# A fused transformer layer: affine on VectorE, squares an iteration ahead, and the first feed-forward batch inside the last attention iterations

## What was changed

Five things are changed:

- The affine step of the first normalisation (`hf`, from the transposed `xh`) moves from ScalarE, at the end of an iteration, to VectorE in the next one, between two row maxima. The cast to `hT` now stands behind one more maximum.
- The squares for the RMS norm are computed one iteration earlier, between two other exponentials, and the load of `X` is issued at the head of the iteration.
- On ScalarE the second exponential stands between the halves of a stack copy. On TensorE the last mix of a batch moves behind the second pair of scores, and the copy of its result moves with it. GpSimd lowers the first half of `tok` before it adds the second.
- The banks of `USES` for the output projection and for the transposed `xh` are exchanged.
- In the last two attention iterations: the normalisation of feed-forward batch 0 starts in the last but one, those of batches 1 and 2 run in the last, all four parts of batch 0's first product and its Gelus stand there too (using `s1` alone), and the second half of the row maxima is transposed earlier. What stood between the loops for this goes.

The diff, cut to its core:

```diff
-        def ff_bank(m):
-
-            return (s1, s2)[m // 4][:, m // 2 % 2, m % 2, :]
+        def ff_bank(n, m):
+
+            return (s1, s1 if isinstance(n, int) and n == 0 else s2)[m // 4][:, m // 2 % 2, m % 2, :]
...
-                (2, -2, by(x2_ready, 1, 1)), (1, 3, by(h_f, 1, 1))]
+                (1, -2, by(x2_ready, 1, 1)), (2, 3, by(h_f, 1, 1))]
         (U_STK1, U_MT1, U_AB, U_QK, U_MT0, U_V, U_STK0, U_WO, U_XT) = (
             (0, 1, 2, 3), 4, 5, (6, 7), 8, 9, (10, 11, 12, 13), 14, 15)
-
-        x2_bank0 = s1[:, 0].rearrange("p t n -> p (t n)")
...
+                if live(b) and live(b + 4):
+                    wait(sp, x_loaded[par], (hb + 2) * 16)
+                    load_x(b + 4, par)
                 put_mixed(b - 1, 1 - par, 1)
...
-                if last(b):
+                if last(b + 1):
                     rstd2(0)
+                if last(b):
+                    h2_lower(0, 0)
+                    rstd2(1)
...
                 if last(b):
-
-                    h2_lower(0, 0)
-                if last(b):
-                    rstd2(1)
+                    g_lower(0, 0, 0)
+                    g_lower(0, 0, 1)
+                    h2_lower(1, 1)
+                    rstd2(2)
+                    g_lower(0, 0, 2)
+                    g_lower(0, 0, 3)
 
...
             pipeline(pool, iteration)
-            h2_lower(1, 1)
             scale_mixed(NB - 2)
-            g_lower(0, 0, 0)
             on_lower(NB - 2)
-            g_lower(0, 0, 1)
+            h2_lower(2, 0)
             scale_mixed(NB - 1)
-            g_lower(0, 0, 2)
-            g_lower(0, 0, 3)
             feed_forward(pool, ff_iteration)
 
 
...
-            def stack(n, par, u, t):
-
-                if live(n):
-                    for h in range(2):
+            def stack(n, par, u, t, half=None):
+
...
+            def square(n, loaded, count):
+
+                if live(n):
+                    wait(act, loaded, count)
+                    wait(act, rin_ready, n)
+                    for t in range(NT):
+                        q = nc.scalar.activation(sq_junk[:, t, :], X[:, bass.ds(n * NT + t, 1), :].rearrange("p o n -> p (o n)"),
+                                                 ACT.Square, scale=1.0 / float(np.sqrt(D)), accum_out=ss[:, t:t + 1])
+                    q.then_inc(squared, 1)
...
                 exp(b, 0)
+                if last(b):
+                    maxima_row(b, 1)
+                    affine2(0, mb[2])
+                stack(s, 1 - par, 1, 0, 0)
+                exp(b, 1)
+                stack(s, 1 - par, 1, 0, 1)
                 mix_out(b - 1, 1 - par, 3)
-                stack(s, 1 - par, 1, 0)
-                exp(b, 1)
                 stack(s, 1 - par, 1, 1)
...
+                if last(b + 1):
+                    maxima_row(b, 1)
+                if first(b):
+                    square(0, x_loaded[0], 16)
...
                 exp(b, 2)
-                maxima_row(b, 1)
+                if not (last(b) or last(b + 1)):
+                    maxima_row(b, 1)
                 on_upper(b - 2)
-                if last(b):
-                    affine2(0, x2_bank0)
                 exp(b, 3)
                 mix_out(b, par, 0)
+                if last(b):
+                    act.wait_ge(summed, 2 * NB)
+                    act.wait_ge(tok_ready, 2 * NB)
+                square(b + 4, x_loaded[par], (hb + 3) * 16)
...
                 exp(b, 4)
                 maxima_row(s, 0)
+                if last(b):
+                    gelu(0, 0)
+                    gelu(0, 1)
                 hi(f, 1)
...
                 exp(b, 5)
                 mix_out(b, par, 1)
+                if last(b):
+                    affine2(1, mb[1])
                 stack(f, par, 0, 0)
                 exp(b, 6)
+                if last(b):
+                    gelu(0, 2)
                 stack(f, par, 0, 1)
                 exp(b, 7)
                 mix_out(b, par, 2)
                 if last(b):
-                    act.wait_ge(summed, 2 * NB)
-                    act.wait_ge(tok_ready, 2 * NB)
-                if live(l):
-                    wait(act, xt_done, l + 1)
-                    wait(act, hT_ready, l)
-                    for k in range(KD):
-                        a = nc.scalar.activation(hf[:, k, :], bank(U_XT)[:, k * SEQ:(k + 1) * SEQ], ACT.Identity,
-                                                 bias=aff[:, 1, k, bass.ds(l, 1)], scale=aff[:, 0, k, bass.ds(l, 1)])
-                    a.then_inc(h_f, 1)
+                    gelu(0, 3)
...
             pipeline(act, iteration)
-            affine2(1, mb[1])
             mix_out(NB - 1, 1, 3)
             on_upper(NB - 2)
-            gelu(0, 0)
-            gelu(0, 1)
-            gelu(0, 2)
-            gelu(0, 3)
+            affine2(2, mb[1])
             feed_forward(act, ff_iteration)
...
                 f, s, l = b + 2, b + 1, b + 3
                 maxima(s, 0)
                 if live(f):
+                    wait(dve, xt_done, f + 1)
+                    wait(dve, hT_ready, f)
+                    for k in range(KD):
+                        a = v.tensor_scalar(hf[:, k, :], bank(U_XT)[:, k * SEQ:(k + 1) * SEQ], aff[:, 0, k, bass.ds(f, 1)],
+                                            aff[:, 1, k, bass.ds(f, 1)], ALU.mult, ALU.add)
+                    a.then_inc(h_f, 1)
+                maxima(s, 1)
+                if live(f):
 
                     wait(dve, h_f, f + 1)
                     wait(dve, v_done, f - 1)
                     v.tensor_copy(hT[:, par, 0], hf[:]).then_inc(h_hi, 1)
-                if last(b):
+                if last(b + 1):
                     norm2(0)
-                maxima(s, 1)
+                if last(b):
+                    h2_upper(0, 0)
+                    norm2(1)
                 maxima(s, 2)
...
                 maxima(s, 7)
-                residual(b - 2)
+                if last(b):
+                    dve.wait_ge(s2_done, 8 * (NB - 1))
+                    g_upper(0, 0, 0)
+                    g_upper(0, 0, 1)
+                    h2_upper(1, 1)
+                    norm2(2)
+                    g_upper(0, 0, 2)
+                residual(b - 2, mb[2] if last(b) else None)
+                if last(b):
+                    g_upper(0, 0, 3)
...
                 def attend(p):
                     scores(b, par, p)
                     scores_for_max(s, odd, p)
-                    if p == 0:
+                    if p == 1:
                         mix(b - 1, odd, 3)
-                    elif p % 2 == 0:
+                    elif p and p % 2 == 0:
                         mix(b, par, p // 2 - 1)
-                    if last(b) and p >= 5 and p < 7:
-                        pe.wait_ge(pool_setup, 4)
-                        ff1(0, 0, p - 5)
 
                 attend(0)
+                if last(b):
+                    maxima_t(b, b, 1)
                 stack(b, s, 1, 0)
                 attend(1)
                 stack(b, s, 1, 1)
-                if last(b):
-                    x2_t(0, x2_bank0)
+                if last(b + 1):
+                    maxima_t(b, b, 1)
                 attend(2)
-                maxima_t(b, b, 1)
+                if not (last(b) or last(b + 1)):
+                    maxima_t(b, b, 1)
+                if last(b):
+                    pe.wait_ge(pool_setup, 4)
+                    ff1(0, 0, 0)
                 rows_ab(b, l)
                 project_qk(b, f, par, 0)
                 attend(3)
+                if last(b):
+                    ff1(0, 0, 1)
                 project_qk(b, f, par, 1)
                 attend(4)
+                if last(b):
+                    x2_t(1, mb[1])
                 maxima_t(b, s, 0)
                 project_v(b, s, odd)
                 attend(5)
+                if last(b):
+                    ff1(0, 0, 2)
                 stack(b, f, 0, 0)
                 attend(6)
+                if last(b):
+                    ff1(0, 0, 3)
                 stack(b, f, 0, 1)
                 attend(7)
-                project_out(b, b - 2)
+                project_out(b, b - 2, mb[2] if last(b) else None)
                 x_t(b, l)
-                if last(b):
-                    x2_t(1, mb[1])
+                if last(b + 1):
+                    pe.wait_ge(mrow_ready, 2 * NB - 1)
+                    x2_t(0, mb[2])
...
-                    wait(pe, gelued, 4 * (n - 1) + i + 1)
+                    if isinstance(n, int) and n < 2:
+                        if n == 0 and i == 0:
+                            pe.wait_ge(maxed, 8 * NB)
+                        if n == 1 and i >= 2:
+                            pe.wait_ge(exped, 8 * NB)
+                        else:
+                            wait(pe, gelued, i - 1 + 4 * n)
+                    else:
+                        wait(pe, gelued, 4 * (n - 1) + i + 1)
                     for m in (2 * i, 2 * i + 1):
                         for k in range(KD):
```

(66 more changed lines are left out.)

## What the kernel has to compute

```python
def _L0_cond_ref(x, c, w_proj, b_proj, rms_weight):
    cq, wq = _activation_quant(c), _weight_quant(w_proj)
    scale, shift = jnp.split(jnp.einsum('btc,dc->btd', cq, wq) + b_proj, 2, axis=-1)
    return _rmsnorm(x, rms_weight) * (1.0 + scale) + shift

def _L1_cond_ref(x, cond, ...):
    h = _ada_norm(x, cond, ln1_g, ln1_b, ada1_w, ada1_b)
    q, k, v = (_split_heads(h @ w + b) for w, b in ((wq, bq), (wk, bk), (wv, bv)))
    q, k = _apply_rotary(q, sin, cos), _apply_rotary(k, sin, cos)
    attn = softmax(q @ k.T / sqrt(16), over keys)
    x = x + (attn @ v, heads joined) @ wo + bo
    h = _ada_norm(x, cond, ln2_g, ln2_b, ada2_w, ada2_b)
    return x + gelu(h @ ff_w1 + ff_b1) @ ff_w2 + ff_b2
```

## Where the time went without the edit

| what | value |
|---|---|
| time, median of 3 runs | 617.5 us (617.46 to 619.82) |
| the profiled execution: time, span | 619.01 us, 617.2 us |
| PE busy | 553.4 us (90%) |
| DVE busy | 402.1 us (65%) |
| ACT busy | 375.2 us (61%) |
| POOL busy | 361.1 us (59%) |
| mean granted TensorE clock | 0.958 |

### Profiler output for the unedited kernel

How to read it: one execution, slowest core, us unless ns; L and a number is a source line. 1 busy time by engine, 2 the same in 40 slices (tenths; PEclk the granted TensorE clock), 3 DMA queues, 4 the chain that set the end, 5 groups by cost and what they waited for, 6 DMA issues and landing times.

```text
span 617.2 us, 15256 instructions
## 1 busy us (share of the span) xinstructions
PE 553.4 (90%) x5469; PEld 452.8 (73%) x5469; DVE 402.1 (65%) x684; ACT 375.2 (61%) x698; POOL 361.1 (59%) x451
## 2 busy tenths in 40 slices
PE   4458899899999999999999998786999999999997
PEld 4236666676677667667766765466999999999997
DVE  6566787788778778777877865524434565665541
ACT  5133677888897888889788877543343343333331
POOL 3363655557555755755575562326777777767764
PEclk9985699999999999999999998876999999999999
DMA  8300011122112112211211211111000000000011
GB/s 272 122 1 1 3 37 54 56 82 79 53 59 72 58 48 80 78 48 58 71 53 54 72 56 43 48 55 53 19 18 19 35 17 17 22 29 17 17 36 35
DMA packets 34894, 31.55 MB, mean 51 GB/s; under 512 B 7266, under 2 KB 33522, under 8 KB 34852
## 3 DMA queue, kind: packets, MB, share of 16 engines
q1 hardware_dynamic: 34852, 30.99, 15.5%
HBM read 17.61 MB, written 12.85 MB: 49 GB/s over the span
## 4 chain that ended last, share of the span: by engine, by line
PE 75%; ACT 7%; DVE 6%; issue 6%; POOL 4%; DMA 1%; SPq 0%; DVEq 0%; ACTq 0%; POOLq 0%
PE mb L984 32%; PE s L984 25%; PE po L984 10%; ACT prob L573 4%; PE mb L1073 3%; ACT stk L596 2%; PE mb L1083 2%; DVE nmax L817 2%; POOL qk L457 1%; PE mb L1138 1%; DMA prob<-in_ada 1%; DVE rot L828 1%; PE mb L1187 1%; DVE rot L826 1%; POOL tok L494 1%
## 5 line engine op out<-in xcount | busy, mean ns | idle before, releaser
L817 DVE TENSOR_REDUCE nmax<-s 128x4 f32<-128x1024 f32 x128 | 156.0, 1219 | 43.8 <-PE s L984 43.7
L573 ACT ACTIVATE prob<-s 128x1024 f32<-128x1024 f32 x128 | 132.5, 1035 | 26.7 <-PE s L984 26.2
L984 PE MATMUL s<-stk 64*128 64x256 f32 x1024 | 107.3, 319 | 15.7 <-ACT prob L573 12.0
L984 PE MATMUL s<-hT,tok 128*128 128x256 f32 x768 | 106.9, 290 | 3.2 <-ACT qk L639 3.2
L984 PEld LDWEIGHTS s<-stk 64*128 64x128 f32 x1024 | 74.6, 194 | 43.5 <-issue 16.0
L984 PE MATMUL mb<-w,stk 128*128 128x256 f32 x768 | 101.9, 282 | 2.1 <-POOL stk L534 2.1
L984 PEld LDWEIGHTS s<-hT,tok 128*128 128x128 f32 x768 | 99.3, 196 | 4.4 <-issue 4.4
L984 PEld LDWEIGHTS mb<-w,stk 128*128 128x128 f32 x768 | 96.2, 190 | 2.6 <-POOL stk L534 2.6
L984 PE MATMUL mb<-wqkv,hT 128*128 128x512 f32 (+1 forms) x384 | 80.2, 351 | 0.0
L596 ACT CAST stk<-mb 128x512 fp32r<-128x512 f32 x128 | 69.2, 597 | 17.4 <-PE mb L1073 16.6
L984 PE MATMUL po<-prob,val 128*32 128x256 f32 x1024 | 70.7, 395 | 0.0
(11 more groups left out here) (137 smaller groups left out, 821.1 us busy)
## 6 DMA issues: line engine op xcount, KB each, us to landing
mixed<-oT SPq DMA_DIRECT2D x32, 256.0 KB, 2.2
X<-in_x SPq DMA_DIRECT2D x16, 256.0 KB, 3.5
on<-mixed SPq DMA_DIRECT2D x32, 128.0 KB
rbc<-rsums SPq DMA_DIRECT2D x32, 128.0 KB
out<-rot SPq DMA_DIRECT2D x16, 256.0 KB, 2.1
prob<-in_ada SPq DMA_DIRECT2D x2, 512.0 KB, 5.8
oT<-in_w SPq DMA_DIRECT2D x1, 1024.0 KB, 9.3
w_raw<-in_w SPq DMA_DIRECT2D x1, 1024.0 KB, 7.3
```

The costliest lines, as they stand in the source:

```text
L573: nc.scalar.activation(prob[:, (p // 2) % 2, 2 * (p % 2):2 * (p % 2) + 2].rearrange("p j t n -> p (j t n)"), s2[:].rearrange("p j t n -> p ...
L817: v.tensor_reduce(dst[:, 8 * u:8 * u + 2, :, i:i + 1], s1[:], AX.X, ALU.max, negate=True).then_inc(maxed, 1)
L984: return nc.tensor.matmul(o, lhs, rhs, start=start, stop=stop, skip_group_check=True)
```

## Timing with the edit

Slower: a run takes 8.3% more time than it did.

| kernel | median, us | ratio to the kernel before | 95% interval |
|---|---|---|---|
| before | 618.15 | 1 | |
| changed | 669.37 | 1.0826 | 1.0796 to 1.0856 |

The changed kernel is 51 us slower. First the page of the changed kernel, whose span is 667.4 us: busy time, share of the span, and number of instructions of each engine; the last row is the granted TensorE clock in tenths, in 40 slices of the span.

The account below looks back on a forecast made before the run. TensorE was taken to set the pace in steady iterations, ScalarE in the last. From 617.5 us, 5 us (steady iterations) and 9 us (turn) were subtracted for about 603 us, 8 times in 10 between 595 and 611.

Parts of the forecast that it names:

- 5 us from the steady iterations: Steady iterations: removing the affine from ScalarE and dealing stack copies anew removes about half of TensorE's 12.6 us waits, 5 us.
- 9 us from the turn to the feed-forward batches: From 369 to 430 us: batch 0's work moved earlier fills TensorE's gaps, returning 9 of about 11 us excess idle time.
- the affine on ScalarE holds up exponentials: Steady iterations: the affine stood right ahead of ScalarE's first exponential; TensorE's waits for exponentials were 8.2 us.
- the waits for ScalarE that the forecast wanted to halve: TensorE's waits in some thirteen steady iterations: 8.2 us for exponentials, 3.0 us stack copies, 1.4 us before transposes.
- The forecast's strongest way to a slower time: Steady iterations: late hT cast and busier VectorE cost 10 us, table loads eat the turn's gain; about 625 us, slower 0.07.
- The exchange of banks: Output projection and transposed xh swap banks; counted as nothing, like the squares and the early load.
- the low clock staying: Turn to the feed-forward batches: TensorE's clock, 0.91, 0.72 and 0.73 before, probably stays low there.
- four more table loads as forecast: Last iteration: Gelus among exponentials make ScalarE load its table about four times more, some 5 us at 1.28 us each.

## Looking back

### Why the prediction was right and wrong

The change made the kernel 8.26% slower (669.37 against 618.15 us); the forecast was 603 us, faster. Its sum had two terms, 5 us from the steady iterations and 9 us from the turn to the feed-forward batches. The first has the wrong sign and the larger error by far; the second came out near its number, but by another way.

1. The steady iterations were forecast to gain 5 us, because ScalarE loses the affine and TensorE had waited for ScalarE. Between iterations 0 and 12 they lost 43.7 us, 32.2 us of it in waits of TensorE and 11.4 us in products at a lower clock, with 3.4 us more up to iteration 0 and 11.7 us more from iteration 12 to the last one. The step that failed: only the engine that gives work away was read, not the queues that the work moves into. The main cause is two new orders in the queues. On VectorE the affine stands behind the first maximum and the cast to hT (the normalised input of the projections) behind the second, so GpSimd, which goes through its queue in order, lowers hT late, and behind it come the bias, onf (the divided mixed values) and rin (the inverse root by which VectorE scales X); in one iteration of the trace VectorE then waits 2.18 us for rin (0.66 us before), and TensorE 2.37 us for the maximum behind that. On GpSimd the lowering of the first half of tok (the parts of queries and keys), which waits for ScalarE, stands ahead of the second addition; ScalarE's second cast, and the exponential queued behind it, come late, and TensorE waits 1.77 us. With both orders put back the kernel takes 630.69 us, 38.7 us less; with only GpSimd's put back 658.67 us, with only the cast's 660.75 us.

2. The Trainium skill, PSUM — Partial Sum Buffer, Engine vs sequencer instructions, states that the queues of ScalarE, VectorE and GpSimd are strictly first in, first out. The trace agrees: rin's squares were done at 207.44 us, an iteration ahead, yet rin started at 230.68 us, behind onf. And with rin alone moved to the head of GpSimd's iteration the waits for maxima from 90 to 369 us fell from 23.4 to 0.5 us and the kernel took 649.72 us, 19.7 us less.

3. The rest of the loss comes through rin too, from the affine's own place on VectorE. With both orders put back 13.5 us over the kernel before remain. Moving rin ahead as well gave 618.07 us (ratio to before 0.9993 to 1.0032), and putting the affine back on ScalarE instead gave 622.31 us: 12.6 and 8.4 us below 630.69 us, and in both VectorE no longer waits for rin from 90 to 369 us.

4. Even then the forecast gain of 5 us is not there. With both orders put back and rin ahead, the twelve iterations take 260.3 us against 257.6 us before. The forecast was right that the affine on ScalarE holds up exponentials: with both orders put back, TensorE waits 5.8 us for them from 90 to 369 us with the affine on VectorE (6.0 us with rin ahead), and 12.3 us with it on ScalarE. But the waits for stack copies grew from 3.0 to 7.3 us, on whichever engine the affine stood, so the waits for ScalarE that the forecast wanted to halve, 12.6 us, are 13.3 us. Whether the new places of the copies and of the last mix or the exchange of banks lengthened them no run separates.

5. The forecast's strongest way to a slower time had the right place and the wrong victim. It named the late cast, but priced a wait of the query/key projection, 0.8 us in an iteration, for 625 us in all (617.5 us and its 10 us make 627.5 us). The projection hardly waits: its weight loads name hT for 0.6 us in the whole execution. What stood behind hT in GpSimd's queue was not followed, and the interleave on GpSimd was not priced at all.

6. The exchange of banks was counted as nothing. It is not: with the affine on VectorE, both orders put back and rin ahead, putting the banks back costs 36.3 us (654.36 against 618.07 us), since a stack copy's bank is then held until VectorE has read it. With the exchange TensorE waits 0.7 us in eleven iterations for a stack copy, 7.3 us in all. Whether that wait is lost time no run separates.

7. The second term, the turn to the feed-forward batches, was to give back 9 us of TensorE's idle time, with the low clock staying. From the start of the last iteration to the end the kernel gained 8.6 us, with four more table loads as forecast; but the idle time fell by 1.7 us only (13.6 to 11.9 us), and 6.9 us went with the clock: nearly the same products took 204.8 us at 1.00 instead of 211.7 us at 0.95. That the number was near is luck: the step that failed is the clock, taken to stay low, and the idle time, taken to go. The longest wait of TensorE in that part fell from 3.2 to 1.8 us; that this kept the clock up was not tried by itself. And some of the work had moved into the last iteration but one: counted from the output projection just ahead of that iteration, the gain is 5.65 us, and 6.1 us in the kernel with both orders put back and rin ahead.

So the turn gained some 6 to 9 us, by how it is cut, and the steady iterations lost over six times as much. The two orders do not add up: each alone costs 28.0 and 30.1 us on the kernel without them, both together 38.7 us. Over the twelve iterations the late cast alone adds 15.8 us of idle time, the interleave alone 15.4 us and both 20.9 us, while the lower clock adds 9.5, 7.9 and 7.6 us. How much the late cast costs with rin already ahead and the interleave gone was not tried.

### What to carry to other kernels

Before moving an operation to a less busy engine, write down what stands behind it in that engine's queue and behind the operations that wait for it in theirs, and follow those to the engine that sets the pace; an unrelated small operation in the same queue can be the one that hurts. An operation whose inputs are ready early belongs ahead of one that waits: moving rin ahead of hT alone gave back 19.7 us. And where two delays share an iteration, undo both before judging either: the single undoings gave 10.7 and 8.6 us, both together 38.7 us.

### What was not expected of the hardware

Pauses of about 2 us in every iteration came with a loss of clock. In one iteration of the changed kernel the clock was still 1.00 behind the wait of 2.37 us, where a mix took 1.07 us, and 0.50, from 241.7 to 244.9 us, behind the wait of 1.77 us that came next. From 90 to 369 us it was 0.94; with both orders put back, where the longest wait was 1.1 us, it was 1.00, and with the affine back on ScalarE too, where the longest was 0.9 us, 0.99. At the lower of the two levels, 1.2 GHz, a mix takes 1.93 instead of 1.07 us and eight scores 1.22 instead of 0.74 us, so part of the pauses is paid again behind them: 11.4 of the 43.7 us over twelve iterations.

A switch between exponential and Gelu cost 1.31 us here, from the end of an exponential at 461.48 us to the Gelu at 462.79 us, the table load of 1.28 us and nothing visible beside it. The Trainium skill, ScalarE: Activation LUTs, What ACT_TABLE_LOAD costs, gives 1283 ns for the load, which the trace shows, and a drain of about 1380 ns on top, which it does not show.
